# Order of work at the start of a mixture-of-experts routing stage: batch 0's choice and slots ahead of batch 1's copies and logits

**Profile.** The page is one execution under the profiler, slowest core; times in us unless marked ns, Lnnn a source line. Parts: engine busy times, 40 slices in busy tenths (PEclk is TensorE's granted clock), DMA queues, the critical chain, the costliest instruction groups (busy, mean ns, idle before and its releaser), DMA issues.

```text
span 1362.8 us, 25046 instructions
## 1 busy us (share of the span) xinstructions
PE 1204.4 (88%) x6900; PEld 888.3 (65%) x6901; DVE 664.6 (49%) x2076; ACT 524.5 (38%) x1005; POOL 410.2 (30%) x328
## 2 busy tenths in 40 slices
PE   4553999999968999999999999999986399999997
PEld 4442999999954445555555546455443399999997
DVE  5673222222224876777777777867742422222221
ACT  4000222222212175566666566656653022222221
POOL 2777444444431010020303020120202334444444
PEclk9999999999988599999999999999988599999999
DMA  8736988888855935453435454454001588888885
GB/s 273 238 103 197 219 211 209 210 210 212 213 109 117 164 48 109 79 131 70 124 68 125 79 110 95 86 133 64 32 21 43 147 212 214 214 211 210 212 209 111
DMA packets 139880, 199.03 MB, mean 146 GB/s; under 512 B 18464, under 2 KB 77856, under 8 KB 139552
## 3 DMA queue, kind: packets, MB, share of 16 engines
q1 hardware_dynamic: 110320, 159.61, 45.8%
q0 software_dynamic: 27456, 36.46, 14.1%
q10 hardware_dynamic: 2032, 2.12, 0.9%
HBM read 136.13 MB, written 63.87 MB: 147 GB/s over the span
## 4 chain that ended last, share of the span: by engine, by line
PE 72%; DVE 8%; issue 6%; POOL 5%; ACT 5%; DMA 2%; ACTq 1%; SPq 0%; POOLq 0%; DVEq 0%
PE ps L592 19%; PE ps L603 18%; PE ps L830 7%; PE ps L866 7%; PE ps L886 6%; POOL xs_lists L454 4%; PE ps L731 4%; DVE mx L855 3%; PE ps L582 2%; ACT probs L873 2%; PE ps L932 2%; PE ps L738 2%; ACT scratch L717 1%; DVE stats L291 1%; PE ps L357 1%
## 5 line engine op out<-in xcount | busy, mean ns | idle before, releaser
L855 DVE TENSOR_REDUCE mx<-ps 128x1 f32<-128x512 f32 x512 | 333.1, 685 | 131.3 <-PE ps L830 129.7
L873 ACT ACTIVATE probs<-ps 128x512 f32<-128x512 f32 x512 | 293.5, 602 | 210.5 <-PE ps L866 203.1
L592 PE MATMUL ps<-xT,scratch 128*128 128x128 f32 x2304 | 283.4, 277 | 0.0
L603 PE MATMUL ps<-w2s,parts 128*128 x1152 | 272.2, 379 | 0.0
L592 PEld LDWEIGHTS ps<-xT,scratch 128*128 128x128 f32 x2304 | 271.6, 194 | 0.1
L635 DVE TENSOR_SCALAR attn<-ps,wrow 128x256 f32<-128x256 f32 x144 | 69.7, 484 | 408.6 <-PE ps L603 279.0
L830 PE MATMUL ps<-kst,qst 128*128 128x512 f32 x512 | 255.7, 513 | 8.8 <-DVE mx L855 6.4
L866 PE MATMUL ps<-qst,kst 128*128 128x512 f32 x512 | 217.0, 427 | 9.1 <-ACT probs L873 6.4
L603 PEld LDWEIGHTS ps<-w2s,parts 128*128 128x128 f32 x1152 | 208.1, 191 | 22.3
L621 ACT ACTIVATE parts<-ps 128x512 f32<-128x512 f32 x144 | 86.0, 597 | 208.8 <-PE ps L592 208.8
L325 POOL TENSOR_TENSOR rstd<-veps,mhalf 128x4 f32<-128x4 f32 x24 | 24.7, 1028 | 466.0 <-DVE veps L300 465.9
(11 more groups left out here) (147 smaller groups left out, 896.3 us busy)
## 6 DMA issues: line engine op xcount, KB each, us to landing
scratch<-in_L_ffn_W SPq DMA_DIRECT2D x144, 512.0 KB, 4.1
parts<-xs_lists SPq DMA_DIRECT2D x144, 130.0 KB, 2.5
qst<-qk_parts SPq DMA_DIRECT2D x96, 128.0 KB, 4.4
kst<-qk_parts SPq DMA_DIRECT2D x90, 128.0 KB, 5.9
qk_parts<-parts SPq DMA_DIRECT2D x28, 256.0 KB
qk_parts<-scratch SPq DMA_DIRECT2D x28, 256.0 KB
x<-in_L_attn_X SPq DMA_DIRECT2D x8, 512.0 KB, 4.5
w2s<-in_L_ffn_W SPq DMA_DIRECT2D x8, 512.0 KB, 6.2
```

Of the source, the lines that this page charges most:

```text
L592: mm = nc.tensor.matmul(ps[:, 2 + w, j * P:(j + 1) * P], w1_ring[:, (u + 3) % 4, c, j * P:(j + 1) * P], xsT[:, w, c * P:(c + 1) * P], star ...
L603: mm = nc.tensor.matmul(ps[:, 6 + w, 0:D], hidT[:, w, c * P:(c + 1) * P], w2s[:, ds(e, 1), c:c + 1, :].rearrange("p a b f -> p (a b f)"), ...
L855: nc.vector.tensor_reduce(mx[:, U % 2, col:col + 1], ps[:, max_bank(U, s), :], AXX, ALU.max).then_inc(s_red, 1)
L873: nc.scalar.activation(probs[:, (32 * U + s) % PSLOTS, :], ps[:, 4 + s % 2, :], ACT.Exp, scale=LOGIT_SCALE).then_inc(s_exp, 1)
```

**Old kernel.**

| | before |
|---|---|
| median of 3 runs | 1370.99 us (1363.15 to 1371.43) |
| the profiled execution | 1364.65 us, span 1362.8 us |
| PE busy | 88% of the span |
| DVE busy | 49% |
| ACT busy | 38% |
| POOL busy | 30% |
| 30 to 40 us: DVE, POOL, PE busy | 6.81, 7.95, 5.49 us of 10 |
| 140 to 160 us: PE, DVE, POOL busy | 20.00, 4.82, 8.23 us of 20 |

**Computes.**

```python
def ffn(xt):
    logits = xt @ Wg
    probs = softmax(logits)
    topw, topi = top_k(probs, 2)
    topw = topw / sum(topw)
    combine = sum(one_hot(topi, 8) * topw[..., None], axis=1)
    h = relu(einsum('nd,edf->enf', xt, W1))
    y = einsum('enf,efd->end', h, W2)
    return einsum('ne,end->nd', combine, y)

x = x + 0.5 * ffn(layernorm(x))
x = x + attention(layernorm(x))
x = x + 0.5 * ffn(layernorm(x))
```

**Change tried.** In the stage's first steps the order of batch 0 and batch 1 is altered on three engines. DVE takes batch 1's statistics before it copies batch 0's transposes, and copies batch 1's transposes only when batch 0's slots are done, ahead of batch 2's rows. ACT copies batch 1's transposes after batch 0's exponential. PE counts batch 0's ranks before batch 1's logits. From step 1 on, each engine's program is as it was. No operation is added or removed.

```diff
@@ -1298,8 +1298,10 @@
         def dve_route0_start(eng):
             for g in range(2):
                 eng.wait_ge(s_x[xbuf(g)], 16)
-                dve_norm(eng, r0.norm, g, xnb(g))
-                dve_route0_copy(eng, g)
+                dve_stats(eng, r0.norm, g)
+                if g:
+                    dve_route0_copy(eng, 0)
+                dve_rows(eng, r0.norm, g, xnb(g))
 
         def dve_route0_copy(eng, g):
             if g:
@@ -1315,6 +1317,8 @@
                 stage(eng, r0, g)
             dve_weights(eng, r0, g, xnb(g))
             dve_slots(eng, r0, g)
+            if g == 0:
+                dve_route0_copy(eng, 1)
             if ahead is not None:
                 dve_rows(eng, r0.norm, ahead, xnb(ahead),
                          (lambda: all_sent(eng, r0, ahead - 4)) if ahead >= 4 else None)
@@ -1333,15 +1337,20 @@
 
         def act_route0(eng, g):
             act_route(eng, r0, g)
+            if g == 0:
+                act_route0_copy(eng, 1)
             if g + 2 < B:
                 act_route0_copy(eng, g + 2)
 
         def pe_route0(eng, g):
-            if g + 1 < B:
-                pe_logits(eng, r0, g + 1)
             if g:
+                if g + 1 < B:
+                    pe_logits(eng, r0, g + 1)
                 eng.wait_ge(r0.slot, NSLOT * g)
-            pe_ranks(eng, r0, g)
+                pe_ranks(eng, r0, g)
+            else:
+                pe_ranks(eng, r0, 0)
+                pe_logits(eng, r0, 1)
             if g + 2 < B:
                 pe_norm(eng, r0.norm, g + 2, xnb(g + 2))
 
@@ -1458,8 +1467,7 @@
                 nc.scalar.copy(
                     kst[:].rearrange("p u (g r) s -> p r (u g) s", r=2)[:, par],
                     ident[:, row:row + 1].unsqueeze(2).broadcast_to([P, 3 * PAIRS, S])).then_inc(s_kones, 1)
-            for g in range(2):
-                act_route0_copy(eng, g)
+            act_route0_copy(eng, 0)
             for g in range(B):
                 act_route0(eng, g)
             e0[2](eng)
```

**Outcome.** The kernel needs nearly the same time, 0.25% less.

In 18 runs each, the kernel after takes 1361.80 us (median; 1359.59 to 1365.78) and the kernel before 1365.18 us (1361.23 to 1371.43). The ratio is 0.9975 with a 95% interval of 0.9964 to 0.9986, which is 1.9 to 4.9 us less. Two of the first three runs of before are the two slowest of the 18, so their median, 1370.99 us, was 5.8 us too high.

The account below looks back on a forecast made before the run. The prediction took POOL's indirect sends to bound the stage: the first send 4.6 us earlier, most of it given back, the stage ending 1.8 us earlier. That gave 1369 us, 1.8 us below 1370.99 us, range 1361 to 1372 us.

Parts of the forecast that it names:

- batch 0's logits would be picked up at about 17.4 us: DVE in the first routing stage: pickup at 17.4 instead of 22.06 us, first POOL send at 23.7 us, 4.6 us earlier.
- most of this is given back: Batch 1's copy waits for batch 0's slots, delaying logits and batch 2's transposes; batch 1's first send at 37.9, not 39.77 us.
- the stage then ends by as much earlier as batch 1's first send: After batch 1's first send, DVE's and POOL's loops keep 11.6 us a batch; the stage ends 1.8 us earlier.
- POOL's sends, almost without a gap, bound the stage: POOL's 64 indirect sends run from 28.36 us; the last lands at about 119.3 us, and the expert matmuls start on that.
- nothing behind the stage changes but its start: Behind the first routing stage, everything was to stay as it was except for starting earlier.
- The strongest way to the other side: An unseen DVE or PE wait delays batch 1's slots beyond 38.63 us, or transfers are disturbed; losing 3 us gives 1374 us.

**Why the prediction was right, and where its size was short.**

The main cause of the gain: at the start of the stage, DVE can begin batch 3's rows only when batch 1's slots are done and POOL has delivered batch 3's inverse root, which it does behind batch 0's eight sends. Before, POOL was the later one (39.57 us against 38.63 us). The change starts batch 0's sends 4.82 us earlier and batch 1's slots are done 2.24 us earlier, so batch 3's rows start at 36.31 us instead of 39.60 us. Of these 3.29 us, 2.91 us reach the last send of the stage. Both ways of moving that start were tried: holding batch 0's first send back by 4.33 us with the slots left early took 2.54 of the 2.91 us away, and letting ACT copy batch 1's transposes, so that the slots came 1.73 us earlier, gained 1.53 us more.

Point by point:

- That batch 0's logits would be picked up at about 17.4 us and the first send start at 23.7 us: right. It was 17.32 and 23.54 us.
- That most of this is given back, because batch 1's copy waits for batch 0's slots and its logits and batch 2's transposes line up behind it: right as a mechanism, shown by the run in which ACT took that copy. The size was off. The forecast had the logits start at 23.7 us and batch 2's transposes at 27.3 us, when the logits end. The logits started at 23.32 us, and the transposes 3.40 us behind them, at 26.72 us, while the logits' row on PE, whose end is modelled, runs to 26.87 us. So batch 1's slots were done at 36.39 us and not at 37.0 us, and its first send started 2.59 us earlier and not 1.9 us. The Trainium skill, "TensorE: Matmul & The Clock Gate", "Architectural detail: the array is 16× 32×32, not 1× 128×128", says that TensorE's queue can take weight loads ahead of matmuls that are still in flight; this trace agrees, as the transposes' weights were loading from 26.51 us, 0.36 us before the logits' row ends.
- That the stage then ends by as much earlier as batch 1's first send, since both loops keep 11.6 us a batch: this is the step that failed. It passed over the 0.97 us in which DVE stood in before, waiting for batch 3's inverse root behind POOL's sends. With the sends early that wait was gone. Batch 2's first send gained 3.33 us (48.42 us instead of 51.75 us), batch 3's 2.86 us (60.45 us instead of 63.31 us), since batch 4's rows waited in turn for POOL, and the last send 2.91 us, against 1.8 us forecast. Of the 3.29 us by which batch 3's rows moved, 2.24 us are the slots, where 1.6 us was forecast, and 1.05 us are the wait that went; 0.38 us were lost again on the way to the last send.
- That POOL's sends, almost without a gap, bound the stage: only half right. The chain runs over them, but not at their own pace: ahead of the first sends of batches 3 to 5 POOL stood idle for 0.67 to 1.06 us. Over four batches after takes 11.64 us each. When ACT copied all transposes of batches 1 to 7, so that the wait for PE's transposes was out of DVE's loop, that idle time was 0.20 us and the same sends took 11.25 us each.
- That nothing behind the stage changes but its start: the profiled executions agree. From the first expert transpose to the end they have 1240.4 us before and 1240.9 us after.
- The strongest way to the other side, batch 1's slots later than 38.63 us, did not come about; they were 2.24 us earlier.

The time, 1361.80 us, lies in the forecast range of 1361 to 1372 us, and no move of over 1% came. But 1369 us was reckoned from a median of 1370.99 us, and the 18 runs put before at 1365.18 us. The time came out 7.2 us below the point and 0.8 us above the lower end, so it is the width of the range, and not the 1369 us, that was met. As a difference, 1.8 us was forecast and the interval of the ratio says 1.9 to 4.9 us; the traces' 2.9 us lies inside it.

**What to carry to other kernels.**

Where two engines feed each other through a loop, find the instruction at which both meet, here the rows that need one engine's slots and the other's inverse root, and read which came last. A gain on one side counts only until the other becomes the later one; here 1.6 us of a 4.8 us earlier start bought nothing. A queue that looks full in the chain of waits may still be running at another engine's pace: compare its period with the sum of its own work, here 11.64 us and 11.25 us. A small operation queued behind long ones on the same engine, here an inverse root of 1.04 us behind eight sends, can be the one that another engine is waiting for.

**What the runs showed that was not expected.**

The two parts of the change don't add. Batch 0's choice and counts ahead of batch 1's copies and logits give 0.79 us alone, batch 1's statistics ahead of batch 0's copy 0.15 us, and both together 2.91 us, in the start of the stage's last send.

The part of the kernel behind the stage varies more from one execution to the next than this whole change moves it. From the first expert transpose to the end of the span, after has 1240.9 us (1360.4 less 119.53) and the kernel in which ACT copies all batches 1241.0 us (1356.9 less 115.89), but the one in which ACT copies batch 1 has 1244.5 us (1362.4 less 117.91), with the same program behind the stage. Over all eight traces it is 1240.4 to 1247.2 us; why is not shown. A step of 1.5 us at the start can be read from the timeline, and not from a few times of the whole.
